# Cross-attention and a quantised feed-forward on one core: feed-forward instructions of 1024 columns, later down products, and a scale chain in PSUM

### What is the reference?

```
x   = x + xattn(layernorm(x), ctx)        # x: (2, 1024, 256); ctx: (2, 77, 192); 8 heads of 64
x   = x + ffn(layernorm(x))
ffn(x):                                    # weights ternary: round(w / mean|w|) in -1..1
    g, u = q(x) @ wq(w_gate).T, q(x) @ wq(w_up).T      # 256 -> 1024
    h    = square(relu(g)) * u
    return q(h) @ wq(w_down).T                         # 1024 -> 256
q(x):  scale = 127 / max(|x| of the row);  round(x * scale) / scale
```

### Which lines change?

Gate and up of tiles 2 to 15 are written as whole rows of 1024 columns in two-bank PSUM tensors; relu, square and the product run once per tile on 1024 columns, and only tiles 0 and 1 keep halves. `g_relu` and `g_sq` have one buffer instead of two of half the size (the same memory). The down product of a tile runs three steps behind instead of two. The step of h is computed by GpSimd (the last tile's still by VectorE). The rounding of x for tiles 5, 7, 9, 11, 13 and 15 goes from GpSimd to ScalarE. The values of the first half's scale chain lie in a PSUM bank, with a copy of the magnitudes into it and a copy of the step out of it, and tile 0's x is rounded after the chain. The second half's chain runs one step earlier, and GpSimd's reciprocal square root for it is split in two (6 tiles and 2).

```diff
 # TensorE
-            def gate_up(t, u, f): ... pe.wait_ge(h_done, last_in_place(t, f) + 1) ...
+            def gate_up(t, u, kind):
+                if kind == GATE:
+                    pe.wait_ge(xqt_copied, t + 1)
...
+                elif t > HALVED and kind == UP:
+                    pe.wait_ge(relu_done, parts_done(t - 1))
+                elif t > HALVED:
+                    pe.wait_ge(h_done, parts_done(t - 2))
+                for k in range(KD):
+                    for f in range(2):
+                        last = pe.matmul(ff_place(t, kind)[:, f * HF:(f + 1) * HF], xq_t[:, u, k, :],
+                                         w_q[:, 2 * kind + k, f * HF:(f + 1) * HF],
+                                         start=(k == 0), stop=(k == KD - 1))
+                last.then_inc(gate_up_done, 1)
             def ff_step(t, n, pair):
-                    gate_up(t + 2, u, 0)
+                    gate_up(t + 2, u, GATE)
                     transpose_xq(t + 3, 1 - u)
-                    gate_up(t + 2, u, 1)
-                    down(t - 2, (n - 2) % SLOTS, pair - 1)
+                    gate_up(t + 2, u, UP)
+                    down(t - 3, (t - 3) % SLOTS, (t - 3) // 2)
 # ScalarE
             def ff_step(t, u):
-                    gate_relu(t + 2, 0)
-                    gate_square(t + 2, 0)
-                    unit_y(t, u)
+                    gate_relu(t + 2)
                     copy_xqt(t + 3, 1 - u)
-                    gate_relu(t + 2, 1)
-                    gate_square(t + 2, 1)
+                    gate_square(t + 2)
+                    unit_y(t, u)
+                if t == 0:
+                    round_x(5, 1)
+                if t in (2, 4, 6, 8, 10):
+                    round_x(t + 5, 1)
 # VectorE
+            def gated(t, u):
+                dve.wait_ge(square_done, parts_done(t))
+                dve.wait_ge(gate_up_done, 2 * t + 2)
+                dve.wait_ge(hr_done, t - 1)
+                dve.tensor_tensor(h_sb[:, u, :], ff_place(t, UP)[:, :], g_sq[:, :], ALU.mult).then_inc(h_done, 1)
             def ff_step(t, u):        # the second half's chain left out
-                    gated(t + 1, 1 - u, 1)
-                    finish(t - 3, 1 - u)
                     magnitude_h(t + 1, 1 - u)
-                    gated(t + 2, u, 0)
-                    step_h(t + 1, 1 - u)
+                    finish(t - 3, 1 - u)
+                    gated(t + 2, u)
                     invert_step_h(t + 1, 1 - u)
+            def scale_place(n, tile, half):
+                if half:
+                    return tile[:, half_of(half)]
+                return bank[6][:, 16 + n * PER_BATCH:16 + (n + 1) * PER_BATCH]
+            def copy_magnitudes():
+                dve.tensor_copy(scale_place(4, x_amax, 0), x_amax[:, half_of(0)]).then_inc(xamax_copied, 1)
             def x_inverted(half):
+                if half == 0:
+                    dve.tensor_copy(x_step[:, half_of(0)], step_of(0)).then_inc(xstep_copied, 1)
-                dve.reciprocal(x_inv[:, tiles], x_step[:, tiles]).then_inc(xcoef, 1)
+                dve.reciprocal(inv_of(half), step_of(half)).then_inc(xcoef, 1)
...
 # GpSimd
+            def step_h(t, u):
+                pool.wait_ge(hamax_done, t + 1)
...
+                pool.tensor_scalar(h_step[:, u:u + 1], h_amax[:, u:u + 1], h_least[:, bass.ds(t, 1)], 1.0 / QMAX,
+                                   ALU.max, ALU.mult).then_inc(hstep_done, 1)
             for t in range(2, TILES):
                 round_h(t, t % 2)
+                if 2 < t + 1 < LAST:
+                    step_h(t + 1, (t + 1) % 2)
                 if t < FIRST_LATE:
                     narrow_h(t, t % 2, t // 2)
-                if inside(t + 4):
-                    round_x(t + 4, t % 2)
+                if t == 3:
+                    pool.wait_ge(xcoef, 13)
+                    round_x(8, 0)
+                if t in (5, 7, 9):
+                    round_x(t + 5, 0)
```

### Where does the old version spend its time?

One profiled execution on the slowest core, in us unless ns is written; L12 is line 12 of the kernel. 1 busy time (PEld: TensorE's weight loads), 2 busy tenths in 40 slices (PEclk: granted clock), 3 DMA queues, 4 the chain that ended last, 5 costly groups with the idle time before them and its releaser, 6 DMA issues.

```text
span 149.5 us, 3189 instructions
## 1 busy us (share of the span) xinstructions
PE 133.8 (89%) x942; PEld 104.5 (70%) x942; DVE 128.1 (86%) x303; ACT 121.5 (81%) x410; POOL 108.0 (72%) x148
## 2 busy tenths in 40 slices
PE   4988999999999999999986999678489999999782
PEld 4976969799999899899986878224155445545571
DVE  0159689898897999997999778999999999999972
ACT  3049997999999899989967997889668899999840
POOL 7047244599999999999774982589958888886520
DMA  4999999600000000000000000033345646764422
GB/s 118 289 349 402 383 363 381 209 7 0 0 2 0 0 4 0 0 0 4 0 0 4 4 0 0 0 70 70 70 105 145 105 115 162 144 107 113 107 91 85
DMA packets 22065, 14.98 MB, mean 100 GB/s; under 512 B 14305, under 2 KB 20642, under 8 KB 22050
## 3 DMA queue, kind: packets, MB, share of 16 engines
q1 hardware_dynamic: 21842, 14.68, 34.1%
q10 hardware_dynamic: 208, 0.12, 0.3%
HBM read 9.29 MB, written 2.10 MB: 76 GB/s over the span
## 4 chain that ended last, share of the span: by engine, by line
PE 31%; POOL 24%; DVE 22%; ACT 9%; issue 6%; DMA 4%; POOLq 1%; SPq 1%; DVEq 0%; ACTq 0%
PE bank L1069 9%; PE bank L1103 6%; PE bank L963 6%; POOL probs L326 5%; POOL xt_lo L343 5%; DMA wv_sb<-wv 4%; ACT expd L474 4%; DVE h_amax L827 3%; POOL xt_sb L350 3%; DVE h_sb L822 3%; PE bank L946 2%; POOL xt_hi L341 2%; POOL w_sb L363 2%; DVE a_lo L770 2%; POOL rstd L318 2%
## 5 line engine op out<-in xcount | busy, mean ns | idle before, releaser
L474 ACT ACTIVATE expd<-bank,exp_bias,rstd 128x77 f32<-128x77 f32 x128 | 51.3, 437 | 2.1 <-DVE exp_bias L635 2.1
L1069 PE MATMUL bank<-w_q,xq_t 128*128 128x512 bf16 x128 | 32.4, 379 | 1.9 <-ACT xq_t L545 1.3
L474 ACT ACTIVATION_READ_ACCUMULATOR expd<-bank,exp_bias,rstd 128x1 f32 x128 | 28.9, 226 | 0.0
L379 POOL TENSOR_SCALAR h_rounded<-h_sb,h_mul 128x1024 f32<-128x1024 f32 (+1 forms) x16 | 17.7, 1106 | 13.2 <-DVE h_mul L842 12.8
L326 POOL TENSOR_TENSOR probs<-expd,inv_sum 128x512 f32<-128x512 f32 x16 | 16.9, 1054 | 10.1 <-DVE inv_sum L640 10.1
L527 ACT ACTIVATE g_relu<-bank 128x512 f32<-128x512 f32 x32 | 19.0, 595 | 6.0 <-PE bank L1069 6.0
L822 DVE TENSOR_TENSOR h_sb<-bank,g_sq 128x512 f32<-128x512 f32 x32 | 21.8, 680 | 0.1
L991 PE MATMUL bank<-bw_hi,pt_hi 128*128 128x256 f32 x80 | 20.5, 291 | 1.2 <-DVE x_sb L660 1.1
L533 ACT ACTIVATE g_sq<-g_relu 128x512 f32<-128x512 f32 x32 | 20.2, 632 | 1.1
L991 PE MATMUL bank<-bw_lo,pt_hi 128*128 128x256 f32 x80 | 19.8, 284 | 0.0
L1069 PEld LDWEIGHTS bank<-w_q,xq_t 128*128 128x128 bf16 x128 | 11.5, 98 | 11.6 <-issue 2.0
(11 more groups left out here) (106 smaller groups left out, 291.1 us busy)
## 6 DMA issues: line engine op xcount, KB each, us to landing
xt_sb<-x_t SPq DMA_DIRECT2D x4, 512.0 KB, 10.8
x_sb<-x SPq DMA_DIRECT2D x8, 256.0 KB, 9.1
out<-x_sb SPq DMA_DIRECT2D x16, 128.0 KB, 2.0
w_sb<-wg_t SPq DMA_DIRECT2D x1, 1024.0 KB, 10.3
w_sb<-wu_t SPq DMA_DIRECT2D x1, 1024.0 KB, 14.0
w_sb<-wd_t SPq DMA_DIRECT2D x1, 1024.0 KB, 15.4
wq_sb<-wq_t SPq DMA_DIRECT2D x1, 512.0 KB, 5.5
wo_sb<-wo SPq DMA_DIRECT2D x1, 512.0 KB
```

The costliest lines, as they stand in the source:

```text
L379: pool.tensor_scalar(h_rounded[:, u, 0:n], h_sb[:, u, 0:n], h_mul[:, u:u + 1], MAGIC, ALU.mult, ALU.add).then_inc(hr_done, 1)
L474: last = act.activation(expd[:, u, h * CTX:(h + 1) * CTX], ps[:, col:col + CTX], ACT.Exp, bias=exp_bias[:, u, h:h + 1], scale=rstd[:, bass ...
L1069: last = pe.matmul(ff_place(t, f)[m], xq_t[:, u, k, :], w_q[:, 2 * m + k, f * HF:(f + 1) * HF], start=(k == 0), stop=(k == KD - 1))
```

### How fast was the old version?

| | before |
|---|---|
| time, median of 3 | 151.4 us (150.89 to 152.74) |
| profiled execution: its own time / its span | 151.69 us / 149.5 us |
| TensorE, VectorE, ScalarE, GpSimd busy | 89%, 86%, 81%, 72% |
| granted TensorE clock | 1.00 |
| chain that ended last | PE 31%, POOL 24%, DVE 22%, ACT 9% |
| GpSimd: round h (L379) / narrow h (L387) | 1106 ns x16 / 1047 ns x13 |
| ScalarE: relu (L527) / square (L533), 512 columns | 595 ns x32 / 632 ns x32 |
| VectorE: product (L822, 512 columns) / maximum (L827, 1024) | 680 ns x32 / 1212 ns x16 |
| GpSimd: round x (L394), from 108 us on | 482 ns x9 |

### Did it help?

Change in run time: -2.8%.

The changed kernel takes 147.15 us (median of 5, 146.94 to 148.40) against 151.40 us before: ratio 0.972 (95% interval 0.968 to 0.976), 4.25 us less. The profiled execution is the slowest of the five, 148.40 us with a span of 146.6. In it the first projection's matmuls waited for their weights and ended later, and everything up to the residual of attention tile 9 comes 1.40 us late (69.56 against 68.16 in the kernel before). Five kernels of the experiments with the same code up to there have this residual between 67.77 and 68.24, so those 1.40 us are no part of the change.

The account below looks back on a forecast made before the run. The prediction took VectorE as the limit of the 3.03 us feed-forward tile. 151.4 - 2.3 (feed-forward) - 1.4 (scale chain) + 0.2 (filling and draining) gave near 147.9, set to 147.6 us for a fuller product saving; range 145.4 to 150.2.

Parts of the forecast that it names:

- The scale chain: Scale chain of x's first half: in PSUM most stretching of its 8-column operations beside GpSimd goes, saving 1.1 to 2 us, say 1.4.
- the feed-forward: Feed-forward tiles: from 3.03 us to an expected 2.85, 0.18 saved on some 13 tiles, 2.3 us in all.
- the filling and draining: Where the pipeline fills and drains: the longer passes give some 0.2 us back.
- a fuller saving on the product: VectorE's joined product: its saving may run fuller than summed, so the likeliest case was put at 147.6, not 147.9 us.
- VectorE is the limit of the tile: Feed-forward: VectorE fills the 3.03 us tile without a gap; TensorE, as busy, waits for VectorE's last residual.
- Later down products take the residual out of TensorE's way: Feed-forward on TensorE: down products a step later end the weight loads' wait for VectorE's residual; no size given.
- The tile: Feed-forward tile: VectorE's work falls to about 2.75 us; with four engines so close, 2.85 was expected.
- The way to slower: Step of h alternating strictly between VectorE and GpSimd: GpSimd tiles of 3.2 us, 14 tiles lose 2.4, end near 153.

### Why was the prediction right?

The feed-forward tile fell from 3.03 to 2.80 us because two limits of 3.03 went together: the step of h left VectorE's full tile, and the down products three steps behind opened a loop from each residual through TensorE and ScalarE back to VectorE. That gave 3.00 us between the first and the last |h| maximum. The scale chain in PSUM gave 1.73 us in the attention stretch that holds it. About 0.4 us came back around. The sum is 4.30, against 4.25 measured (151.40 to 147.15 us; 147.6 was predicted).

The mechanisms that I named were there, but the loop had no price in my sum, and that the change opened it was in part luck: with the down products left two steps behind, my sum would have been the same, and the kernel took 156.21 us. The terms were also off in both directions (the feed-forward by 0.7, the chain by 0.3, the filling and draining by 0.2 the other way), and the reason for going from a sum of 147.9 to 147.6, a fuller saving on the product, did not come.

- **"VectorE is the limit of the tile" was half of it.** I read TensorE's wait for the last residual as a sign of VectorE's load. It was an edge of a loop as long as VectorE's work: residual, next down product (it reuses the residual's PSUM bank), gate, relu and square, product, residual but one, 6.06 us for two tiles. With the step of h moved alone in the kernel before, VectorE had room and the loop held the tile at 3.05 us, the kernel at 151.13. With everything else changed and the step put back on VectorE, the loop was open and VectorE held the tile at 3.02, the kernel at 150.24. Either alone leaves the tile where it was; with both gone, in the changed kernel, it is 2.80. The kernel before with the step moved and the loop shortened (the residual ahead of the product) came to 2.94 only, 2.98 over eight tiles, and 150.37 us: GpSimd was the next limit there. The changed kernel has the step between GpSimd's rounding and narrowing and not behind them, and with it all four GpSimd instructions of a tile take 2.82 and not 2.94.
- **"Later down products take the residual out of TensorE's way" was right, and had no price in the sum.** In the new schedule it decides most: with down products two steps behind again the loop closes at 7.23 us for two tiles, longer than the 6.06 before, since it now holds whole rows and the maximum ahead of the residual, and the kernel takes 156.21 us. Moving the residual one step earlier as well opens it, and the kernel takes 147.47. So the lateness is not the cause; the step between residual and next down product is.
- **The tile: 2.85 expected, 2.80 measured.** VectorE's slots came near to what I summed, 2.81 for 2.75: maximum 1.13, residual 0.42, product 1.14, reciprocal 0.12. Joining two products saved 0.04. I added 0.10 for four engines that close to each other, and no such cost showed: VectorE is busy 10.00 of 10 us, and 0.21 us more TensorE work per tile left VectorE's tile at 2.81 for seven tiles and cost 1.4 us only at the end. The feed-forward term was therefore put too low, 2.3 for 3.00.
- **The scale chain: 1.4 expected, 1.73 measured.** The mechanism was right. With only the operands put back in SBUF, in the new order, the stretch grew from 10.22 to 11.86 us and the kernel took 149.12. Three 128x8 operations there ended 0.01 to 0.03 us after the GpSimd instruction running beside each (75.08 after 75.07); in PSUM the operation that had taken 0.98 us took 0.17.
- **Filling and draining: 0.2 us expected back for the longer passes, 0.43 measured** (0.25 ahead of the first maximum, 0.18 behind the last). That the longer passes are the cause is not shown; tiles 0 and 1 still run in halves.
- **The way to slower did not exist in that size.** GpSimd's tile with a rounding of x was put at 3.2 us. It measures 2.82 (with all roundings of x back on GpSimd, rounding of h at 120.63 and 123.45), and the kernel then takes 147.69. I had added durations and hand-overs; the four instructions (rounding, step, narrowing, rounding of x) follow each other 1.09, 0.25, 1.03 and 0.45 us apart, less than their durations.

The Trainium skill, "Perfetto Trace Analysis", section "Optimizing Scalar/DVE Operations", warns that work moved between VectorE and GpSimd may not help, since they share an SBUF port. Moved alone, the step of h indeed brought nothing (151.13 us), but the trace puts VectorE's wait on the loop, 0.24 us for ScalarE, and its long operations last no longer than before (maximum 1.21 us, product 0.69). With the loop open the move was worth 3.1 us.

What stays open: no run put the halves of 512 columns back with all else kept, so what the whole rows gave beyond the 0.04 on VectorE is not shown; nor was the earlier chain of x's second half taken back alone.

### What carries over to other kernels?

An engine without a gap may share its limit with a loop of the same length: before moving work off it, follow one buffer round through every engine, from its release to its next release, and divide by the tiles the loop spans. If both give the tile time, take both away or expect nothing from one, and then ask which engine is next. And put an engine's successive instructions into a sum by the distances of their starts, not by their durations.

### What did the runs show of the hardware?

- VectorE operations of 128x8 with SBUF operands ended within 0.03 us of the end of the GpSimd instruction that was running, three times (74.08 and 74.05, 75.08 and 75.07, 77.14 and 77.11 us), so that they took 0.63, 0.84 and 0.96 us. A reciprocal of the same size was not held: 0.19 us in the midst of a GpSimd instruction of 1.04. The second half's chain, left in SBUF, still pays this: 0.83 us for the first product of its steps, 1.04 for one operation that took 0.18 before.
- TensorE can hide a shortfall for a long time. With 0.21 us more work per tile it fell behind 0.12 a tile, and VectorE's tile showed nothing of it from tile 5 to tile 12; then one tile took 4.49 us, where it took 3.38 without that work.
- Two GpSimd instructions of which the second needs the first's result (128x1024, rounding and narrowing) started 1.21 us apart, though the first lasts 1.12. A small instruction of 0.29 us put between them moved the second to 1.34, so it cost 0.13.
